# An edge network in which the sync queue fetches one tile in 128 row by row

### Which function is being tuned?

```
h  = relu(layernorm(x))                      # [12500, 48]
x1 = x + L0(h)                               # graph convolution
h  = relu(layernorm(x1))
edge = concat(h[src], h[dst], edge_attr_16)  # [400000, 112]
m    = relu(relu(edge @ W1 + b1) @ W2 + b2) @ W3 + b3
out  = x1 + segment_sum(m, dst) / max(count(dst), 1)
```

### What does the change do?

The loops of the sync queue, GpSimd and TensorE now hold 32 groups instead of eight. In a group whose turn in such a cycle is the last (31), GpSimd leaves out the gather of the fourth tile. Its 128 source numbers are loaded by the sync queue at turn 0 into one partition, and at the thirteen even turns 6 to 30 the queue loads nine or ten of them into registers and issues one DMA of 512 bytes for each row, into a buffer of its own. TensorE waits for the two semaphores of those rows instead of the gather's. The bases of both windows of a pair now come by one register load. In the stage after the edge network, which handles targets outside their window, three semaphores are merged into one. Cycles that begin at group 768 or later (the last 14 groups) gather all tiles.

```diff
+CYCLE = 32
+OWN_TILE = GROUP - 1
...
+def own_rows(s, first, step):
+    turns = range(first, CYCLE, step)
+    k = turns.index(s)
+    return range(k * P // len(turns), (k + 1) * P // len(turns))
...
+                BEHIND = DEPTH - 2
+                def has_own(q, s):
+                    return not isinstance(q, int) or q - s + CYCLE <= NE
+                def own_of(q, s):
+                    return s == CYCLE - 1 and has_own(q, s)
+                def load_own(eng, q):
+                    tile = q * GROUP + OWN_TILE
+                    eng.dma_start(own_idx[:, :], src_col[:, bass.ds(tile, 1)].rearrange("p o -> o p"),
+                                  allow_slow_non_contiguous=True).then_inc(own_idx_loaded, 16)
+                def fetch_rows(eng, kind, q, s, first, step):
+                    if s == first:
+                        eng.wait_ge(own_idx_loaded, (q - first) // 2 + 16 if isinstance(q, int) else
+                                    nc.s_assert_within((q - first) >> 1, 0, NE) + 16)
+                        eng.sem_inc(any_turn, 1)
+                    rows = own_rows(s, first, step)
+                    nodes = nc.values_load_multi_w_load_instructions(
+                        own_idx[0:1, rows[0]:rows[-1] + 1], engines=[kind], min_val=0, max_val=N - 1,
...
+                    for r, node in zip(rows, nodes):
+                        eng.dma_start(own_got[r:r + 1, :], p_tab[bass.ds(node, 1), :]).then_inc(own_landed[r % 2], 16)
...
-                    def node_rows(q, s):
-                        base = load_base(sp, q)
+                    def node_rows(base, s):
...
-                        node_rows(q, s)
-                        node_rows(q + 1, s + 1)
+                        bases = nc.values_load_multi_w_load_instructions(
+                            sched[0:1, 0, bass.ds(q, 2)], engines=[mybir.EngineType.SP], min_val=0, max_val=N - 1,
...
+                        node_rows(bases[0], s)
+                        node_rows(bases[1], s + 1)
...
-                    paced(sp, NE, step, DEPTH)
+                        if turn == 0 and has_own(q, turn):
+                            load_own(sp, q + (CYCLE - 1))
+                        if turn >= BEHIND and has_own(q, turn):
+                            fetch_rows(sp, mybir.EngineType.SP, q, turn, BEHIND, 2)
+                    paced(sp, NE, step, CYCLE)
...
                         for j in range(GROUP):
-                            gather(pool, p_got[s % UNROLL], half_of(idx[s // 2], s), gathered[s % UNROLL][j], [j])
-                    paced(pool, NE, step, DEPTH)
+                            if j != OWN_TILE or not own_of(q, turn):
+                                gather(pool, p_got[s % UNROLL], half_of(idx[s // 2], s), gathered[s % UNROLL][j], [j])
+                    paced(pool, NE, step, CYCLE)
...
+                    def own_tile(q, s):
+                        for landed in own_landed:
+                            pe.wait_ge(landed, (q + 1) * (P // 2 * 16 // CYCLE))
+                            pe.sem_inc(pe_turns, 1)
+                        pe.matmul(each_tile(z1[s % 2])[OWN_TILE], own_got[:, :], ident_f[:, :], start=False, stop=False,
+                                  is_transpose=True, skip_group_check=True)
...
-                        source_tile(q, s, 3)
+                        if own_of(q, turn):
+                            own_tile(q, s)
+                        else:
+                            source_tile(q, turn, 3)
                         node_part(q, s)
-                    paced(pe, NE, step, DEPTH)
+                    paced(pe, NE, step, CYCLE)
```

More of the change, by code:

```diff
@@ L1753, in build_gnn @@
             h2 = [sb(f"h2_{k}", [P, GROUP, H], F32, life) for k in range(2)]
+            own_idx = sb("own_idx", [1, P], I32, life)
+            own_got = sb("own_got", [P, H], F32, life)
             x_dst = sb("x_dst_d", [P, GROUP], F32, life)
@@ L1773, in build_gnn @@
                 gathered = [[sem(f"gathered{s}_{j}", ctx) for j in range(GROUP)] for s in range(UNROLL)]
+                own_idx_loaded = sem("own_idx_loaded", ctx)
+                own_landed = [sem(f"own_landed{k}", ctx) for k in range(2)]
                 cnt_turned = sem("cnt_turned", ctx)
@@ L1789, in slot_count @@
                     return in_slot(q, s, DEPTH, per)
+                BEHIND = DEPTH - 2
+                assert ((NE - CYCLE) // CYCLE * CYCLE + CYCLE - 1) * GROUP + OWN_TILE < EDGES // P and CYCLE % DEPTH == 0
+                def has_own(q, s):
[14 more added lines that the diff above has]
+                        own_idx[0:1, rows[0]:rows[-1] + 1], engines=[kind], min_val=0, max_val=N - 1,
+                        skip_runtime_bounds_check_because="they are the sources of edges, each below N")[1]
+                    for r, node in zip(rows, nodes):
+                        eng.dma_start(own_got[r:r + 1, :], p_tab[bass.ds(node, 1), :]).then_inc(own_landed[r % 2], 16)
                 def half_of(pair, s):
@@ L1796, in _, with step @@
                 def _(sp):
-                    def node_rows(q, s):
-                        base = load_base(sp, q)
+                    def node_rows(base, s):
                         rows = q_tab[bass.ds(base, SPAN), :].rearrange("n (m h) -> m n h", m=PLANES)
                         sp.dma_start(q_win[s][:, :], rows).then_inc(pair_loaded[s // 2], 16)
-                    def step(q, s):
+                    def step(q, turn):
+                        s = turn % DEPTH
                         if s % 2:
@@ L1815, in step @@
                         sp.dma_start(ef[j][0:EF, :], edge_t[:, bass.ds(q * W, 2 * W)]).then_inc(pair_loaded[j], 16)
-                        node_rows(q, s)
-                        node_rows(q + 1, s + 1)
+                        bases = nc.values_load_multi_w_load_instructions(
+                            sched[0:1, 0, bass.ds(q, 2)], engines=[mybir.EngineType.SP], min_val=0, max_val=N - 1,
+                            skip_runtime_bounds_check_because="each is at most N - 1 by its making")[1]
+                        node_rows(bases[0], s)
+                        node_rows(bases[1], s + 1)
                         if isinstance(q, int) and q == 0:
                             sp.dma_start(cnt_acc[:, :], zero_b[:, 0:2 * NPP // P].bitcast(F32)).then_inc(cnt_zero, 16)
-                    paced(sp, NE, step, DEPTH)
+                        if turn == 0 and has_own(q, turn):
[3 more added lines that the diff above has]
+                    paced(sp, NE, step, CYCLE)
                 @block.gpsimd
                 def _(pool):
-                    def step(q, s):
+                    def step(q, turn):
+                        s = turn % DEPTH
                         pool.wait_ge(idx_loaded[s // 2], slot_count(q, s, 16))
@@ L1847, in _, with landed_of, source_tile @@
                 def _(pe):
-                    def source_tile(q, s, j):
-                        pe.wait_ge(gathered[s % UNROLL][j], in_slot(q, s % UNROLL, UNROLL, 16))
+                    def own_tile(q, s):
[4 more added lines that the diff above has]
+                                  is_transpose=True, skip_group_check=True)
+                    def landed_of(q, turn, j):
+                        if j != OWN_TILE or turn % UNROLL != UNROLL - 1:
+                            return in_slot(q, turn % UNROLL, UNROLL, 16)
+                        here = (turn // UNROLL + 1) * 16
+                        if isinstance(q, int):
+                            return (q - turn) // CYCLE * (CYCLE // UNROLL - 1) * 16 + here
+                        return nc.s_assert_within((q - turn) >> 1, 16, NE) * (CYCLE // UNROLL - 1) + here
+                    def source_tile(q, turn, j):
+                        s = turn % DEPTH
+                        pe.wait_ge(gathered[s % UNROLL][j], landed_of(q, turn, j))
                         pe.sem_inc(pe_turns, 1)
@@ L1883, in segment, with step @@
                         sum_main(pe, seg_ps[s % 2], h2[s % 2], hot[s % UNROLL]).then_inc(seg_made, 1)
-                    def step(q, s):
+                    def step(q, turn):
+                        s = turn % DEPTH
                         first(q, s)
-                        source_tile(q, s, 0)
+                        source_tile(q, turn, 0)
                         if past(q, 1):
                             second(q - 1, (s - 1) % 2, range(0, GROUP // 2))
-                        source_tile(q, s, 1)
+                        source_tile(q, turn, 1)
                         if past(q, 1):
                             second(q - 1, (s - 1) % 2, range(GROUP // 2, GROUP))
-                        source_tile(q, s, 2)
+                        source_tile(q, turn, 2)
                         if past(q, 2):
                             segment(q - 2, (s - 2) % UNROLL)
-                        source_tile(q, s, 3)
+                        if own_of(q, turn):
+                            own_tile(q, s)
+                        else:
```

(24 more changed lines are left out.)

### Where does the old version spend its time?

The page is one execution under the profiler, slowest core; times in us unless marked ns, Lnnn a source line. Parts: engine busy times, 40 slices in busy tenths (PEclk is TensorE's granted clock), DMA queues, the critical chain, the costliest instruction groups (busy, mean ns, idle before and its releaser), DMA issues. The chain is left out here.

```text
span 6174.1 us, 150875 instructions
## 1 busy us (share of the span) xinstructions
PE 5303.8 (86%) x40298; PEld 4297.8 (70%) x40299; DVE 3558.4 (58%) x11415; ACT 1708.7 (28%) x3091; POOL 4076.7 (66%) x3903
## 2 busy tenths in 40 slices
PE   4885999999999778888888888888888888888888
PEld 4883899999999656666666666666666666666666
DVE  8998999999996644444444444443444344434434
ACT  3336666666663321111111111111111111111110
POOL 0106667666664467777777777777777777777776
PEclk9998999999999888888988888988988888888888
DMA  9206999999998733333333333333333333333332
GB/s 164 33 0 160 277 289 288 287 291 289 290 292 264 177 109 85 83 83 85 83 83 84 83 85 83 83 85 83 85 83 83 84 84 85 83 83 85 84 83 69
DMA packets 653789, 816.44 MB, mean 132 GB/s; under 512 B 426283, under 2 KB 471053, under 8 KB 653115
## 3 DMA queue, kind: packets, MB, share of 16 engines
q1 hardware_dynamic: 478251, 592.65, 32.9%
q0 software_dynamic: 175360, 221.63, 16.6%
HBM read 563.36 MB, written 250.47 MB: 132 GB/s over the span
## 5 line engine op out<-in xcount | busy, mean ns | idle before, releaser
L1734 POOL DMA_INDIRECT p_got<-p_tab,idx_d x3128 | 2967.1, 949 | 967.5 <-issue 928.7
L1694 PE MATMUL z<-ident_f,p_got 128*128 128x128 f32 x3128 | 995.7, 319 | 580.6 <-DMA p_got<-p_tab,idx_d 563.7
L1720 ACT ACTIVATE h<-z,b_col 128x512 f32<-128x512 f32 x782 | 537.5, 687 | 3398.1 <-PE z L1865 3394.3
L1694 PEld LDWEIGHTS z<-ident_f,p_got 128*128 128x128 f32 x3128 | 538.7, 172 | 1025.9 <-issue 1012.9
L1700 PEld LDWEIGHTS z<-w_sb,h 128*128 128x128 f32 x6256 | 995.8, 226 | 301.9 <-issue 296.5
L1700 PE MATMUL z<-w_sb,h 128*128 128x128 f32 x6256 | 1132.5, 315 | 0.9 <-ACT h L1720 0.9
L1073 PE MATMUL a_ps<-tile_r,pair_l 128*128 128x288 fp8e5 x5280 | 1041.6, 287 | 75.8 <-DVE tile_r L1160 45.6
L910 POOL DMA_INDIRECT sum_tab<-val_s,idx_s x496 | 788.0, 1589 | 470.0 <-ACT val_s L1027 336.4
L1094 PE MATMUL out_ps<-gw,a_got 121*128 121x144 bf16 x11340 | 1079.0, 225 | 7.6 <-DMA a_got<-a_tab 7.6
L1724 DVE TENSOR_TENSOR h<-z,nb 128x512 f32<-128x512 f32 x782 | 541.0, 692 | 915.8 <-PE z L1700 895.3
L1684 PE MATMUL z<-ef,w1c_sb 128*128 128x512 f32 x1564 | 967.6, 705 | 31.8 <-DMA q_win<-q_tab 22.1
(11 more groups left out here) (202 smaller groups left out, 3739.5 us busy)
## 6 DMA issues: line engine op xcount, KB each, us to landing
a_tab<-stage SPq DMA_DIRECT2D x330, 576.0 KB
a_got<-a_tab SPq DMA_DIRECT2D x330, 576.0 KB
rel<-rel_row SPq DMA_DIRECT2D x391, 192.0 KB
p_got<-p_tab,idx_d POOLq DMA_INDIRECT x3128, 2.5
ef<-in_edge_t SPq DMA_DIRECT2D x391, 64.0 KB
q_win<-q_tab SPq DMA_DIRECT2D x782, 24.0 KB
src_bc<-src_row SPq DMA_DIRECT2D x124, 128.0 KB
a_tab<-big SPq DMA_DIRECT2D x22, 472.5 KB
```

The costliest lines, as they stand in the source:

```text
L1694: pe.matmul(each_tile(z1)[j], p_rows[:, j, :], ident_f[:, :], start=False, stop=False, is_transpose=True, skip_group_check=True)
L1734: pool.indirect_dma_start(p_rows[:, j, :], None, p_tab, bass.IndirectOffsetOnAxis(idx[:, j:j + 1], 0)).then_inc(landed, 16)
```

### What were the times without the change?

| | before |
|---|---|
| time, median of 3 runs | 6163.96 us (6163.33 to 6190.45) |
| profiled execution: its own time / span | 6176.01 / 6174.1 us |
| granted TensorE clock, mean | 0.908 |
| PE busy | 5303.8 us (86%) |
| DVE busy | 3558.4 us (58%) |
| ACT busy | 1708.7 us (28%) |
| POOL (GpSimd) busy | 4076.7 us (66%) |
| gathers, L1734, x3128 | 2967.1 us busy, 967.5 us idle before them |

### Faster or slower?

The kernel needs nearly the same time, 0.34% less.

| | before | after |
|---|---|---|
| time, median of 26 runs | 6165.22 us (6158.24 to 6190.45) | 6144.94 us (6139.40 to 6167.52) |
| ratio | | 0.9966, 95% interval 0.9957 to 0.9974 |
| profiled execution: its own time / span | 6176.01 / 6174.1 us | 6151.47 / 6149.2 us |
| granted TensorE clock, mean | 0.908 | 0.932 |
| from the first gather to the last | 3921.6 us | 3889.8 us |

A forecast was written before the change was run, and what follows sets the result against it. GpSimd's gather issue was taken to bound the edge network: 24 gathers x 1.253 = 30 us off 6164 gives 6134 us, plus 3 us allowed for the loop and the queue, so 6137 us, range 6124 to 6180.

The forecast's parts named there:

- GpSimd's issue sets the pace, and 24 gathers are worth 30 us: Edge network: GpSimd takes 1.253 us per gather, almost all its own issue; leaving out 24 gathers saves 30 us.
- TensorE has room, and the longer loops cost GpSimd nothing: Edge network: TensorE waits 148 us in 1000, covering the second wait; even 0.6 us stalls at 23 returns cost only 14 us.
- The sync queue fits, though narrowly: Sync queue: 91 us free per 16-pair cycle holds 13 loads (14 us) and 128 rows at 0.45 to 0.55 us.
- The dear row: Sync queue rival: a row costs 0.85 us, cycle 192 us against 159, about 6,890 us; slower by over 0.5% given 0.23.

### Why was the prediction right on the whole, and where it missed?

The forecast was 6137 us in a range of 6124 to 6180, most likely within half a per cent of before; measured were 6145 us, 0.34% faster. The range held no gain at all as well, so what counts is the mechanism.

**GpSimd's issue sets the pace, and 24 gathers are worth 30 us.** Shown, and the main cause of the outcome. A gather takes 1.25 us with its idle time both before and after, and 24 x 1.25 = 30. With those gathers left out and no row fetched, the kernel took 6133.0 us against 6162.8, 30 us less; with the loops of 32 groups alone it took 6162.1, no change. In the profile the stage became 31.8 us shorter. TensorE's granted clock also was higher with the change, 0.932 against 0.908, but with the rows fetched and all gathers kept it was as high (0.933) and the time unchanged (6163.3 us), so the gain does not come from there.

**TensorE has room, and the longer loops cost GpSimd nothing.** Right. TensorE's waits for gathered rows went from 148 to 163 us in 1000, and GpSimd shows no gap at a return of the loop by itself.

**The sync queue fits, though narrowly.** It fits only just, and this is the step that missed its sizes. The queue's free time was forecast well: 91 us in a cycle of 32 groups, and with the long loops and the joint register load alone it waited 2133.9 us in 386 pairs, 88 us in the 16 of a cycle. The price of the new work was not. Forecast were 69 us for the 16 pairs, 14 us for 13 register loads of 1.1 and 128 rows at 0.45 to 0.55 us, some 141 to 153 us in the 159 that GpSimd needs for a cycle. A row was cheaper, (3036.02 - 3032.05) / 10 = 0.40 us, 51 us for 128. But a load of nine or ten numbers took 2.57 us in the median and 2.2 in the mean, 28 us for 13, and the return of the queue's long loop some 3 us more than a step inside it, which the sum did not have. The turns with rows take 9.8 to 11.6 us, the last one of a cycle 14, and the cycle comes to 159.2 us: as much as GpSimd's 127 gathers. That it fits is in part luck, for the two misses run against each other: with rows at the forecast 0.45 to 0.55 us and the loads as they are, the cycle would come to an estimated 166 to 178 us, and the queue would hold GpSimd up. The queue's waiting fell from 1614.9 to 15.5 us. It is exactly full, and whichever of the two engines is the slower in an execution decides: in one profiled execution of the change, with a gather of 944 ns in the median, GpSimd waited eleven times for source numbers, 6.2 us in all; in another two of it, and in one of the variant in which ScalarE has more work before it needs GpSimd's operations, all with gathers of 947 ns, it waited for none.

At the return of the loop the sync queue's next instruction comes 2.4 to 3.0 us after the branch in all 22 cases of an execution with rows, and one code packet starts 0.9 us after it; with the long loops alone it comes 0.2 us after the branch, and no code packet starts there. The Trainium skill (Runtime: NRT & Kernel Launch, Instruction fetch mechanics) says that a taken branch whose target lies outside a small window of code has to fetch it first. The traces agree so far: the code queue moved 257 packets with rows and 96 without, and the pause stands at the branch. That the fetch is what lasts those 3 us was not tried by itself.

**The dear row.** The rival that a row costs what a window's issue does, 0.85 us, did not come about: a row took the queue 0.40 us, of which its DMA instruction is 0.225.

**What stays open.** Of the 31 us in the stage, 20 were measured in 26 runs and 28 and 24 in two later series of five, whose intervals overlap with the first. Two losses were seen. One lies ahead of the stage: two executions of the changed kernel with equal stages (3889.8 and 3889.9 us) differ by 11 us, by which the first gather started later in the one; there a GpSimd operation took 26.91 us, against 6.29 in the other and 1.4 to 13.2 in all executions but that one. The other is the full queue. With rows in place of the gathers the stage took 3888.9 to 3890.2 us in four executions, whether a gather took 944 ns in the median or 947; with all gathers kept it took 3913.7 and 3914.3 us at 944 ns and 3921.6 at 947. So the stage gained 32 us at the slower gather and 25 at the faster, where the queue's 159.2 us for a cycle set the pace. These are single executions on several chips. How often either loss happens is not known, and how the missing 3 to 11 us divide between them is not settled.

### What carries over to other kernels?

Work taken from the engine that sets the pace pays in full only while the engine that takes it over stays below the same period. Price the whole of the new work on its own queue, register loads and the return of a longer loop with it, and not only the transfers. Where two queues come out at the same period, as here at 159 us, the next step of the same kind should bring nothing; that is argued from the two periods and was not tried.

### What did the runs show of the hardware?

One GpSimd instruction on 98 numbers a partition took between 1.35 and 26.91 us in nine executions, while VectorE ran products of two SBUF operands almost without a break: 1.35 or 1.36 us in three kernels, 6.29 in four, and 26.91, 6.29 and 13.17 in three executions of one and the same kernel. The Trainium skill (SBUF — State Buffer, Who interferes with whom) has such VectorE operations contend with GpSimd's reads through a shared pair of ports; the traces fit that (the VectorE product that began at 271.04, as the wait of 26.91 us ended, took 2.11 us instead of 2.02), but no run took VectorE's work away.

A register load of nine or ten numbers took 2.57 us in the median (1.1 to 2.7), and one of the two bases together 0.65 against 0.56 for a single base. Loading two at once nearly halves the price of a number, 0.32 us against 0.56; at ten it was still 0.26.

TensorE's granted clock is higher wherever rows are fetched, whether the gathers stay or go: 0.931 to 0.940 as a mean of the program in five profiled executions, 0.908 to 0.911 in the four without (in all executions whose clock is on record 0.926 to 0.940 and 0.903 to 0.914). In the edge network, from 4000 to 5000 us, the changed kernel and the one without row fetches on the same chip (stretch, length, busy us of PE, PEld, DVE, ACT, POOL, granted clock, DMA share, GB/s):

```profile
4000.00:5000.00 1000.00, 823.87 (x4616) 608.07 (x4615) 403.86 (x1404) 137.41 (x200) 753.65 (x798) 0.93 0.32 85
```

```profile
4000.00:5000.00 1000.00, 848.03 (x4616) 643.84 (x4615) 405.94 (x1407) 138.18 (x201) 756.75 (x799) 0.88 0.32 84
```

The same number of matmuls took 24 us less of TensorE's time, which brought nothing, as TensorE waits for GpSimd here. Why the clock is granted more often was not found.
